# New interleaving of the decode steps, finer first loads, and a reordered tail in a two-layer quantised FFN on 8 cores

## What was changed

The loops of steps are replaced by one explicit list for each engine, and many steps change place or engine. The first full units come in loads of one unit. x is loaded after the fourth group of codes and from rows that are contiguous for a partition; the gather waits for unit 2's own load. The 32 repeated products ahead of y are gone. The 11 products of the down LoRA term go to four row groups of a PSUM bank, which ScalarE and VectorE add up. VectorE multiplies the activations ahead of splitting the 8-bit weights. In the tail x2 is copied in halves, ScalarE does the rounding of the gate side, the transposed values are copied in halves by both engines, and products are issued between the transposes. The second set of layer 1 products comes one down unit later.

```diff
+WHOLE = ()
+PIECES = tuple((g, h) for g in range(GROUPS) for h in ((None,) if g in WHOLE else (0, 1)))
...
-WAIT_FOR_COND, WAIT_FOR_Q, WAIT_FOR_QI = 32, 10, 9
+TD_PARTS, TD_ROWS = 4, 32
+WAIT_FOR_Q, WAIT_FOR_QI = 8, 9
...
+        def code(p, dt):
+            g, h = PIECES[p]
+            view = ring if dt is F32 else ring.bitcast(I32)
+            return view[:, place(g, 0, GROUP) if h is None else place(g, h * half(g), (h + 1) * half(g))]
...
-            sp.dma_start(ring.bitcast(I32)[:, 0:HEAD + half(0)], first).then_inc(first_in[0], 16)
-            sp.dma_start(code(0, 1, I32), nf_q[0][:, half(0):2 * half(0)]).then_inc(first_in[1], 16)
+            sp.dma_start(ring.bitcast(I32)[:, 0:HEAD + half(0)], first).then_inc(half_in[0], 16)
+            sp.dma_start(code(1, I32), nf_q[0][:, half(0):2 * half(0)]).then_inc(half_in[1], 16)
+            sp.dma_start(code(2, I32), nf_q[1]).then_inc(half_in[2], 16)
             sp.dma_start(spread_f[:], spread).then_inc(spread_in, 16)
-            sp.dma_start(scale_rows[:], sc_rows).then_inc(scale_rows_in, 16)
-            load_q(1)
+            sp.dma_start(scale_rows[:].rearrange("r (u n) -> r u n", u=SPREAD_UNITS), sc_rows.rearrange("u r n -> r u n")
+                         ).then_inc(scale_rows_in, 16)
+            sp.dma_start(code(3, I32), nf_q[2]).then_inc(half_in[3], 16)
             load_q(2)
-            sp.dma_start(xt[:], x_t.rearrange("k p s -> p k s")).then_inc(x_in, 16)
             load_q(3)
+            sp.dma_start(xt[:].rearrange("p k s -> p (k s)"), x_t).then_inc(x_in, 16)
             load_q(4)
             load_scales(0)
             load_q(5)
...
             pool.wait_ge(index_done, 4)
-            pool.wait_ge(q_in[1], 16)
+            pool.wait_ge(half_in[3], 16)
             gather(cond_f[:], cond_w, 0, cond_in)
...
+            def copy_y():
+                act_.wait_ge(pe_y, 1)
+                act_.activation(yt[:].rearrange("p k s -> p (k s)"), ps[:, Y_BANK, :], ACT.Copy, scale=CODE_UNIT
+                                ).then_inc(y_done, 1)
+
             act_.preload_act_table(ACT.Silu)
...
-                    step(2 * g, i)
-                    if g >= 2 and i < BACK:
-                        step(2 * g - 1, FRONT + i)
-
-            step(14, 0)
+            step(0, 0)
+            step(0, 1)
+            step(0, 2)
+            step(1, 1)
+            step(1, 2)
+            step(1, 3)
+            step(1, 4)
+            step(2, 1)
+            step(2, 2)
...
+            step(8, 1)
+            step(6, 5)
+            step(8, 2)
+            copy_y()
+            step(8, 3)
+            step(9, 2)
+            step(8, 4)
...
-            act_.wait_ge(pe_td, 1)
+            act_.wait_ge(pe_td, TD_PARTS)
             act_.activation(act_t[FLAST:FLAST + RANK, FT - 1, :], ps[0:RANK, TD_BANK, 0:S], ACT.Copy, scale=0.5
-                            ).then_inc(td_done, 1)
+                            ).then_inc(td_part, 1)
 
             act_.wait_ge(pe_x2, 1)
-            act_.activation(x2b[:], ps[:, DOWN_BANK, :], ACT.Copy).then_inc(x2_done, 1)
...
             act_.activation(x1_tok[:], ps[:, X1_BANK, :], ACT.Copy).then_inc(x1_tok_done, 1)
-            for g in range(2):
-                act_.wait_ge(pe_qt, g + 1)
-                act_.activation(q_t[:, g].rearrange("p k s -> p (k s)"), ps[:, QT_BANK + g, :], ACT.Copy,
-                                bias=-ROUND).then_inc(qt_done, 1)
+            act_.wait_ge(q_steps, 5)
+            act_.activation(xsm[:, 0, :], xsm[:, 0, :], ACT.Copy, scale=quant[:, 0, 2:3], bias=ROUND).then_inc(gate_ready, 1)
+
+            def turned(g, h):
+                act_.wait_ge(pe_qt, 2 * g + h + 1)
+                act_.activation(q_t[:, g, 2 * h:2 * h + 2, :].rearrange("p k s -> p (k s)"),
+                                ps[:, QT_BANKS[g][h], 0:HALF], ACT.Copy, bias=-ROUND).then_inc(qt_done, 1)
+
+            turned(0, 0)
+            turned(0, 1)
+            turned(1, 1)
             act_.wait_ge(pe_g, 1)
             act_.activation(gu_f[:, 0, :], ps[:, QG_BANK, 0:I1], ACT.Silu, scale=quant[:, 0, 1:2]).then_inc(g_silu, 1)
             act_.wait_ge(pe_qi, 1)
-            act_.activation(qi_t[:].rearrange("p k s -> p (k s)"), ps[:, QI_BANK, 0:IK * S], ACT.Copy,
-                            bias=-ROUND).then_inc(qi_done, 1)
+            act_.activation(qi_t[:, 0, :], ps[:, QI_BANKS[0], 0:S], ACT.Copy, bias=-ROUND).then_inc(qi_done, 1)
...
+            indices()
+            step(1, 0)
+            step(0, 3)
+            step(0, 4)
+            step(0, 5)
+            step(0, 6)
+            step(2, 0)
+            weights(0)
+            step(1, 5)
+            step(1, 6)
+            weights(1)
+            step(2, 3)
+            step(2, 4)
+            step(2, 5)
+            step(2, 6)
+            weights(2)
+            step(5, 0)
+            step(4, 1)
+            step(3, 4)
+            step(5, 2)
+            step(3, 5)
+            step(4, 3)
+            step(5, 4)
+            step(4, 4)
+            weights(3)
...
-            for k in range(IK):
-                parts(HK + k, wqd, wqd_p, k)
-
             for i in range(QUADS):
                 a = act_t[:, quad(i)[0]:quad(i)[-1] + 1, :]
                 dve.wait_ge(a_silu, i + 1)
                 dve.tensor_tensor(a, a, quad_psum(i, 1), ALU.mult).then_inc(a_done, 1)
 
-            def quantise(xs, g, steps, first, ready):
+            for k in range(HK):
+                parts(k, wqg, wqg_p, k)
+
+            td = act_t[FLAST:FLAST + RANK, FT - 1, :]
+            for n in range(1, TD_PARTS):
+                dve.wait_ge(td_part, n)
+                dve.scalar_tensor_tensor(out=td, in0=ps[n * TD_ROWS:n * TD_ROWS + RANK, TD_BANK, 0:S], scalar=0.5, in1=td,
+                                         op0=ALU.mult, op1=ALU.add).then_inc(td_part if n < TD_PARTS - 1 else td_done, 1)
+
...
+            def smallest_step(xs, g, steps, first):
                 dve.wait_ge(steps, first)
                 dve.tensor_reduce(quant[:, g, 0:1], xs, AX_X, ALU.max, apply_absolute_value=True).then_inc(steps, 1)
                 dve.wait_ge(steps, first + 1)
                 dve.tensor_scalar(quant[:, g, 1:2], quant[:, g, 0:1], 1.0 / QMAX, 1e-8, ALU.mult, ALU.max).then_inc(steps, 1)
                 dve.wait_ge(steps, first + 2)
                 dve.reciprocal(quant[:, g, 2:3], quant[:, g, 1:2]).then_inc(steps, 1)
-                dve.wait_ge(steps, first + 3)
+
+            def rounded(xs, g, steps, last, ready):
+                dve.wait_ge(steps, last)
                 dve.tensor_scalar(xs, xs, quant[:, g, 2:3], ROUND, ALU.mult, ALU.add).then_inc(ready, 1)
 
             dve.wait_ge(rows_in, 16)
-            dve.wait_ge(x2_done, 1)
-            dve.tensor_tensor(xsm[:, 0, :], x2b[:], inv_g, ALU.mult).then_inc(q_steps, 1)
-            quantise(xsm[:, 0, :], 0, q_steps, 1, q_ready)
+            for h in range(2):
+                n = slice(h * HALF, (h + 1) * HALF)
+                dve.wait_ge(x2_done, h + 1)
+                dve.tensor_tensor(xsm[:, 0, n], x2b[:, n], inv_g[:, n], ALU.mult).then_inc(q_steps, 1)
+            smallest_step(xsm[:, 0, :], 0, q_steps, 2)
             dve.tensor_tensor(xsm[:, 1, :], x2b[:], inv_u, ALU.mult).then_inc(xs_u_done, 1)
-            quantise(xsm[:, 1, :], 1, xs_u_done, 1, q_ready)
+            smallest_step(xsm[:, 1, :], 1, xs_u_done, 1)
+            rounded(xsm[:, 1, :], 1, xs_u_done, 4, up_ready)
+            dve.wait_ge(pe_qt, 3)
+            dve.tensor_scalar(q_t[:, 1, 0:2, :].rearrange("p k s -> p (k s)"), ps[:, QT_BANKS[1][0], 0:HALF], ROUND, 0.0,
+                              ALU.subtract, ALU.add).then_inc(qt_up_done, 1)
...
+            smallest_step(it_f[:], 2, i_steps, 3)
+            rounded(it_f[:], 2, i_steps, 6, qi_ready)
+            dve.wait_ge(pe_qi, 2)
+            dve.tensor_scalar(qi_t[:, 1, :], ps[:, QI_BANKS[1], 0:S], ROUND, 0.0, ALU.subtract, ALU.add
+                              ).then_inc(qi_up_done, 1)
 
...
             pe.wait_ge(x_in, 16)
-            for _ in range(WAIT_FOR_COND):
-                pe.matmul(ps[:, Y_BANK, 0:S], xt[:, 0, :], xt[:, 1, :], start=True, stop=True)
...
-                if u == down_end[1]:
+                if u == down_end[1] + 1:
                     all_quads(1)
...
-                                   start=(f == 0), stop=(f == FT - 1))
-                return mm
+                    row = f % TD_PARTS * TD_ROWS
+                    mm = pe.matmul(ps[row:row + RANK, TD_BANK, 0:S], ad_f[0:r, f * RANK:(f + 1) * RANK], act_t[0:r, f, :],
+                                   start=(f < TD_PARTS), stop=(f + TD_PARTS >= FT))
+                    if f + TD_PARTS >= FT:
+                        mm.then_inc(pe_td, 1)
...
-            def turn_q(g):
-                pe.wait_ge(q_ready, g + 1)
+            def turn_q(g, ready):
+                pe.wait_ge(ready, 1)
                 for k in range(HK):
```

(195 more changed lines are left out.)

87 lines of the change are left out of this document (33 added, 54 removed).

## The computation

```python
y = einsum('bsi,boi->bso', x, cond_weight[id_a])
W = NF4_CODE[q].reshape(-1, 64) * absmax[:, None]        # gate, up (1792 x 512) and down (512 x 1792)
x = x + einsum('bsm,hm->bsh', silu(y @ Wg.T) * (y @ Wu.T), Wd)
...
gate = x @ W_gate.T + (x @ A_gate[id_b].T) @ B_gate[id_b].T * 0.5     # 1376 wide, up likewise
act = silu(gate) * up
x2 = act @ W_down.T + (act @ A_down[id_b].T) @ B_down[id_b].T * 0.5
...
xs = bf16(x2) * inv_smooth                                # for gate and for up
scale = max(max(abs(xs), axis=-1) / 127, 1e-8)
q = clip(round(xs / scale), -127, 127)
inter = bf16(clip(silu(gate_out) * up_out, -10, 10))      # 256 wide, quantised again, then the down product
out = x + quantised_down(inter)
```

## The kernel as it stood

| what | value |
|---|---|
| time, median of 3 runs | 143.59 us (143.28 to 144.03) |
| time of the profiled execution | 143.53 us |
| its span (slowest core) | 141.7 us |
| spans of the 8 cores | 139.7 to 141.7 us |
| mean granted TensorE clock | 0.829 to 0.842 |
| busy: TensorE / VectorE / ScalarE | 121.7 / 90.5 / 83.4 us |
| mean of one 128x1024 step: ScalarE / VectorE | 1009 / 665 ns |
| moved by DMA | 27.77 MB |

### Profiler output for the unedited kernel

The page is one execution under the profiler, slowest core; times in us unless marked ns, Lnnn a source line. Parts: engine busy times, 40 slices in busy tenths (PEclk is TensorE's granted clock), DMA queues, the critical chain, the costliest instruction groups (busy, mean ns, idle before and its releaser), DMA issues.

```text
span 141.7 us, 1929 instructions; the slowest of 8 cores (139.7 to 141.7 us)
## 1 busy us (share of the span) xinstructions
PE 121.7 (86%) x788; PEld 106.6 (75%) x788; DVE 90.5 (64%) x146; ACT 83.4 (59%) x101; POOL 14.4 (10%) x16
## 2 busy tenths in 40 slices
PE   0295899819999998649999999999999999998882
PEld 0240899819999998649999999999999544476761
DVE  0609898999899979999679590429943100038152
ACT  3819999999998999996999759000003100031210
POOL 0003000084000000000000000399000000000000
PEclk9999999885888888876888888888888888888887
DMA  3999999999999999999999998100000000000002
GB/s 110 261 254 331 330 323 333 341 291 355 337 316 362 325 321 353 285 341 335 310 268 342 319 251 312 47 0 0 5 0 0 0 0 0 5 0 0 0 0 74
DMA packets 7688, 27.77 MB, mean 196 GB/s; under 512 B 608, under 2 KB 1528, under 8 KB 7168
## 3 DMA queue, kind: packets, MB, share of 16 engines
q1 hardware_dynamic: 7296, 25.76, 56.7%
q0 software_dynamic: 384, 1.89, 4.0%
HBM read 27.39 MB, written 0.26 MB: 195 GB/s over the span
## 4 chain that ended last, share of the span: by engine, by line
PE 59%; ACT 22%; DVE 10%; DMA 6%; SPq 1%; issue 1%; DVEq 0%
ACT ring L348 20%; PE ps L657 17%; PE ps L615 13%; PE ps L630 11%; PE ps L717 9%; DVE ring L444 6%; DMA ring<-in_nf_q 6%; PE ps L710 2%; PE ps L759 2%; PE ps L744 2%; PE ps L674 2%; DVE ring L463 2%; PE ps L752 1%; ACT q_t L425 1%; PE ps L661 1%
## 5 line engine op out<-in xcount | busy, mean ns | idle before, releaser
L348 ACT ACTIVATE ring<-ring 128x1024 int32<-128x1024 int32 (+5 forms) x80 | 75.1, 1009 | 7.8 <-DMA ring<-in_nf_q 3.1
L444 DVE TENSOR_SCALAR ring<-ring 128x1024 int32<-128x1024 int32 (+5 forms) x74 | 45.8, 665 | 7.8 <-DMA ring<-in_nf_q 4.1
L615 PE MATMUL ps<-yt,ring 128*128 128x128 f32 x224 | 33.3, 325 | 6.8 <-DVE ring L463 3.5
L615 PEld LDWEIGHTS ps<-yt,ring 128*128 128x128 f32 x224 | 32.7, 239 | 7.4 <-DVE ring L463 3.9
L657 PE MATMUL ps<-x1t,w1g 128*128 128x128 f32 x88 | 19.6, 310 | 0.0
L657 PE MATMUL ps<-x1t,w1u 128*128 128x128 f32 x88 | 19.4, 308 | 0.0
L657 PEld LDWEIGHTS ps<-x1t,w1g 128*128 128x128 f32 x88 | 15.7, 223 | 0.2
L657 PEld LDWEIGHTS ps<-x1t,w1u 128*128 128x128 f32 x88 | 15.7, 223 | 0.0
L630 PE MATMUL ps<-ht,ring 128*128 128x128 f32 x112 | 15.5, 308 | 0.0
L630 PEld LDWEIGHTS ps<-ht,ring 128*128 128x128 f32 x112 | 15.2, 223 | 0.0
L717 PE MATMUL ps<-w1d,act_t 128*128 128x512 f32 (+1 forms) x22 | 12.4, 715 | 0.0
(11 more groups left out here) (60 smaller groups left out, 85.1 us busy)
## 6 DMA issues: line engine op xcount, KB each, us to landing
ring<-in_nf_q SPq DMA_DIRECT2D x10, 1024.0 KB, 19.8
w1g<-in_w_g SPq DMA_DIRECT2D x4, 704.0 KB, 24.1
w1u<-in_w_u SPq DMA_DIRECT2D x4, 704.0 KB, 24.2
w1d<-in_w_d SPq DMA_DIRECT2D x2, 1280.0 KB, 25.6
scale_dn<-in_sc_dn SPq DMA_DIRECT2D x1, 1792.0 KB, 23.8
consts<-in_rows SPq DMA_DIRECT2D x1, 1152.0 KB, 16.7
wqg<-in_wq_gu SPq DMA_DIRECT2D x1, 1024.0 KB, 16.6
scale_gu<-in_sc_gu SPq DMA_DIRECT2D x1, 896.0 KB, 21.7
```

Source lines behind the costliest of these rows:

```text
L348: act_.activation(code(g, h, written), code(g, h, read), ACT.Copy, scale=a, bias=b).then_inc(step_done[p], 1)
L444: dve.tensor_scalar(code(g, h, written), code(g, h, read), a, b, ALU.mult, ALU.add).then_inc(step_done[p], 1)
L615: mm = pe.matmul(ps[:, GU_BANKS[j], (slot + g) * P:(slot + g + 1) * P], w[:, (2 * k + g) * P:(2 * k + g + 1) * P], yt[:, k, :], start=(k = ...
```

## On the chip

The edit saved 4.6% of the run time.

| what | before | after |
|---|---|---|
| time, median | 143.55 us (143.28 to 144.03) | 137.57 us (136.45 to 138.72) |
| ratio | | 0.954 (0.949 to 0.959) |
| time of the profiled execution | 143.53 us | 136.45 us |
| its span (slowest core) | 141.7 us | 134.7 us |
| mean granted TensorE clock by core | 0.829 to 0.842 | 0.888 to 0.914 |

By the medians the kernel gained 6.0 us (143.55 - 137.57), by the ratio, which leaves out one disturbed run, 4.6%. First the windows of the changed kernel on its slowest core; the columns are those of the earlier trace rows, busy time of TensorE, its weight loads, VectorE, ScalarE and GpSimd. They answer to the earlier trace rows: TensorE still waits for the decode, but after the first stretch at half clock it works at 1.00, where it worked at 0.81 before, until the clock falls near 74.8 us in the last window shown.

What follows compares the result with a forecast made beforehand. Decode on ScalarE and VectorE was taken to bind up to 68 us, then TensorE and the chain of small tail steps. Sum: 143.6 - 4.5 + 0.7 - 1.5 - 1.1 = 137.2 us, range 134.2 to 140.4.

Steps and rivals of the forecast that it cites:

- 4.5 us less in layer 0: Layer 0 gate and up products: earlier decode and fewer TensorE waits let them end near 63 us instead of 68.
- 0.7 given back by new waits for the down units: Layer 0 down units: TensorE may newly wait for them, giving back 0.7 us of the gain.
- 1.5 from the LoRA term of the down product: Down LoRA: 22 instructions at the pace of those in row groups save about 2 us, of which 1.5 counted.
- 1.1 from the tail: Tail: halved copies, gate rounding beside the up side and products between transposes save about 1.1 us.
- The step: Layer 0 decode: one load per unit lets ScalarE and VectorE go on some 3 us sooner; 4.5 us counted.
- The step's own sum: Gate and up: 224 instructions at 0.133 us need about 30 us, from about 31, so can end near 63.
- The premise that y comes no later than before: Start of gate and up: their end near 63 us was claimed if y comes no later than now.
- gate and up at 0.81 throughout: TensorE in gate and up: 224 instructions all at 0.133 us, about 30 us, without falls to 0.56 after waits.
- the step's mechanism: Gate and up: earlier decode removes TensorE's waits of 2.31 and 1.2 us and the slow-clock restarts; 4.5 us counted.
- y without the repeated products: y product: computed at a cold clock, perhaps 2 us longer, mostly hidden as ScalarE's copy stood 2.6 us after its end.
- The rows gave 2 us: Down LoRA: profile showed 1.15 us for 8 instructions against 1.30 us for 32 in row groups, saving about 2 us.

## Looking back

### Why the prediction was right, and where it wasn't

The forecast was 137.2 us, from 4.5 us less in layer 0, 0.7 given back by new waits for the down units, 1.5 from the LoRA term of the down product and 1.1 from the tail. Measured were 137.57 us. The main cause on the chip of the comparison is split in two about equal parts. With the new loads and the new order of the decode the stages up to the LoRA input product of layer 1 end 3.15 us earlier (medians of the cores, 99.55 to 96.4 us), and the down product with its LoRA and the tail are 3.55 us shorter (2.1 and 1.45). Against the forecast the first part came 0.65 us short and the second 0.95 us over, so the sum is closer than its terms. The stages add up to 6.7 us and the medians of the kernel's time to 6.0, because in two of the four executions of the changed kernel some cores had lower clocks than in the traced one.

**Layer 0: the size about right.** The step said that with one load per unit the decode goes on 3 us sooner, so that gate and up end near 63 us instead of 68. The decode did start sooner: VectorE's first step on a full unit began at 7.80 us instead of 10.45. But the scales for the first units now landed at 8.89 us, 2.8 us later than before, VectorE waited 1.82 us for them and ScalarE 1.52 behind it. The last gate and up weights came only 1.35 us earlier (62.45 to 61.1, medians). What the new order also did is that those of the unit before the last came 3.7 us earlier (61.3 to 57.5), so after the last weights TensorE has one unit left to multiply and not two. Gate and up ended 3.4 us earlier (67.1 to 63.7) and not 4.5. The step's own sum, 30 us from 31, ends at 61; the 2 us up to 63 that it left for waits had no term. With the scales' load put ahead of the first full unit, on a second chip, the kernel took 129.13 us instead of 130.33, and the last weights came at 61.0 instead of 62.2. So 1.2 us of the missing part are shown to be the late scales; the rest wasn't traced. The premise that y comes no later than before also missed: the copy of y stands later in ScalarE's new list, and the first product that needs it began at 32.6 us instead of 31.0 (medians).

**The clock: the assumption that failed, at little cost.** I reckoned gate and up at 0.81 throughout, 224 instructions at 0.133 us, with TensorE's waits and cold restarts nearly gone. On this chip the waits stayed: 7.1 us ahead of these products on the slowest core, 6.8 before. Gone was the low clock: they were busy 28.6 us instead of 33.3, because every core was granted 1.00 until about 74 us, but for some microseconds at 0.50 after a gap, where before every core had fallen to 0.81 by 25 to 28 us. The kernel before ended with two units in one piece, partly at half clock:

```profile
62.16 5.84 PE L615 MATMUL ps<-yt,ring 128*128 128x128 f32 x32 [2.32 <-DVE ring L463]
```

In the changed kernel the last unit took 2.05 us. The end of these products depends little on the clock, as the last weights decide it and a faster TensorE waits longer for them.

Two kernels that ran on the second chip show it at the clock that the step assumed: the kernel before without its repeated products, and the kernel before with the new loads and the new order alone. In each, two traced cores fell to 0.81 at 35 to 37 us. On these cores gate and up ended at 63.0 and 63.4 us instead of 67.0 and 67.2, 3.9 us earlier on average, and one wait of 1.1 us was left between the products where there had been two of 2.6 and 2.3. Of this 0.8 us went back in the down units, up to the LoRA input product, which started at 96.3 and 96.6 us instead of 99.6 and 99.7. So there the step's mechanism holds, waits and give-back included, and its 3.1 us are as much as the 3.15 of the first chip with its faster clock. How much of the 3.15 us the later fall carries can be bounded. In another execution of the changed kernel cores 0 and 1 had mean clocks of 0.849 and 0.853 and spans of 135.5 and 136.5 us, against 134.5 and 134.7 at 0.889 and 0.888, so 1.0 and 1.8 us over the whole kernel. And two cores that ran the same layer 0 and fell at 37.5 us started the LoRA input product at 96.9 and 97.7 us, against 96.4, so 0.5 to 1.3 us.

**Why the clock fell later isn't settled.** The explanation at hand was the 9 us of repeated products. With them put back, the traced run had six cores that never fell to 0.81 and two that fell at 75.7 us. With the old order in place of the new, no core of the traced run fell to 0.81. Neither alone brings the early fall back reliably. Nor does the order of work fix the moment: with only the splits of the 8-bit weights moved, which comes after 92 us, two cores fell at 37.5 us where the changed kernel's traced cores fell at about 74. Of the traced cores that fell early, those with the repeated products ahead of y did so at 25 to 28 us (first chip) and those without at 35 to 38 (second chip), so the products may set when an early fall comes. But 0.81 comes and goes from one execution to the next on the second chip, and the case of the first chip stays open.

**y without the repeated products: as forecast.** It took 6.22 us instead of 4.16, and ScalarE's copy still came later than its end, 3.2 us on the slowest core (2.8 before). With the new loads, keeping them would even have cost about 1.3 us (131.68 against 130.33), because x lands later and they would hold y back to 27 to 31 us.

**LoRA: right mechanism, undersized.** The rows gave 2 us, or 2.3 with 22 instructions at 1.30 / 32 us, and I counted 1.5. The 22 instructions went from 3.19 us of the chain (1.15 + 1.15 + 0.89) to 1.16 (0.39 + 0.39 + 0.38), and nothing was given back, since the joining adds are done before the two tiles of the down product that they hide under. With the old LoRA put back, at a clock of 1.00, the stretch was 1.7 us longer. The Trainium skill, page TensorE: Matmul & The Clock Gate, section Measured speedup vs the span model, gives 2.38 times for three column groups as its own measurement; here four groups gave 3.19 / 1.16 = 2.75 times.

**Tail: slightly undersized**, 1.45 us against 1.1. Halved copies took 0.39 us in place of 0.60, and from the first transpose of the quantised values to the last gate and up product it took 3.90 us (123.22 to 127.12) in place of 5.34 (128.78 to 134.12), as the second transposes and all later products followed without a gap. No run put the old tail back alone. LoRA and tail together are the difference between the kernel with the splits still ahead and the one with the layer 0 half alone: 3.4 us on cores at 0.81 and 2.6 at 1.00 (medians of the spans).

**What the prediction left out: the splits.** It had no word on the activations going ahead of the splits of the 8-bit weights. Where the comparison was made that is worth nothing: at 0.81 VectorE was through the splits at 104.2 us and then waited 3.80 us for the activations' input. This row of the kernel before shows the wait:

```profile
108.01 1.28 DVE L569 TENSOR_TENSOR act_t<-act_t,ps 128x512 f32<-128x512 f32 x2 [3.80 <-ACT act_t L414]
```

On the second chip, with the splits put back ahead of the activations, cores at 0.81 had spans of 134.8 us against 135.0 in the changed kernel, so nothing again. At 1.00 it is the largest single part: the spans were 133.4 us against 127.0, and the kernel took 136.67 us instead of 130.33. That is 6.4 of the 9.4 us that cores at 1.00 gain from the whole change (136.4 to 127.0 us). The new loads and order alone gain them 0.4 us, because TensorE then waits for the splits. Three things lie behind the wait; no run separates them. A faster TensorE has the activations' inputs ready at about 100 us instead of 105. The splits are slowed by GpSimd scaling the same weights beside them, 1.5 and 1.6 us each instead of 0.42 and 0.69. And in the wait of 4.31 us the clock falls, so that TensorE comes back at half clock and the window from the wait on shows 0.67. The Trainium skill, page SBUF — State Buffer, section Who interferes with whom, names an exclusive lock on the port pair that VectorE and GpSimd share; the slow splits beside GpSimd agree with it. The same wait also shows in the kernel before without its repeated products: its cores at 1.00 waited up to 6.15 us for the splits. But its time (143.51 against 142.32 us) was set by cores at 0.81, which had no such wait and started the LoRA input product at the same 99.6 us as the kernel before.

### What to carry to other kernels

When small loads are pulled forward, look at what they push back: here a 56 KB load of scales behind a 512 KB load of codes cost 1.2 us of what the finer loads had won. Put work that nobody waits for yet behind work on the chain, even when the profile shows slack between them: a slack of 3.8 us at one TensorE clock was a wait of 2.4 to 5.8 us at another. Compare cores at the same granted clock before a gain is shared out: the medians gave the new loads and order 3.5 us on the second chip, of which cores at 1.00 show 0.4. And where a term follows from rows, don't shave it by feel: the rows gave 2 us for the LoRA term, and 2.0 was measured.

### What the runs showed of the hardware

- The same change gained 6.0 us on one chip and 12.9 us by the medians on another. The difference goes with the granted clock: on the second chip cores at 0.81 gained 5.5 us, and those that never fell to it gained 9.4. The clock differs between chips, and between executions and pairs of cores on one chip, and what is on the critical path differs with it.
- A gap in TensorE's work costs twice. After 3.7 us without work at about 30 us the clock of the next 3.76 us was 0.50 on the slowest core of the changed kernel, but after gaps of 1.82 and 1.50 us at 57 to 62 us it stayed at 1.00 there.
- VectorE's float32 copy and subtraction of 128x512 took 1.49 and 1.64 us while GpSimd multiplied float32 tiles, and 0.42 and 0.69 once it was done. GpSimd's own six operations took 8.7 us with the splits beside them and 7.4 without.
